# Fused eight-core decoder: finer attention steps with masks added by TensorE, head scaling on another engine, wider scan products

**Profiler page.** One profiled execution on the slowest core, in us unless ns is written; L12 is line 12 of the kernel. 1 busy time (PEld: TensorE's weight loads), 2 busy tenths in 40 slices (PEclk: granted clock), 3 DMA queues, 4 the chain that ended last, 5 costly groups with the idle time before them and its releaser, 6 DMA issues. The chain is left out here.

```text
span 822.4 us, 13214 instructions; the slowest of 8 cores (812.1 to 822.4 us)
## 1 busy us (share of the span) xinstructions
PE 736.6 (90%) x5134; PEld 560.1 (68%) x5134; DVE 576.1 (70%) x1284; ACT 354.7 (43%) x823; POOL 109.2 (13%) x67
## 2 busy tenths in 40 slices
PE   5778999989988999988888888999999999999974
PEld 3556588878878889987676666555676676676641
DVE  5786568566586999899788889975455455443287
ACT  1214436565664134432354134426446446447510
POOL 2112332000008443742000000000000000000000
PEclk9786859999999899999999999999999999999985
DMA  5740000000000000000000000000000000000000
GB/s 140 173 126 1 2 1 1 1 2 1 1 1 1 1 1 2 2 1 1 1 1 1 1 0 1 2 1 1 1 2 1 2 2 1 2 1 1 2 1 13
DMA packets 20922, 10.11 MB, mean 12 GB/s; under 512 B 5806, under 2 KB 20604, under 8 KB 20860
## 3 DMA queue, kind: packets, MB, share of 16 engines
q1 hardware_dynamic: 20860, 9.26, 4.4%
HBM read 9.00 MB, written 0.26 MB: 11 GB/s over the span
## 5 line engine op out<-in xcount | busy, mean ns | idle before, releaser
L2060 DVE CUSTOM_DVE_ANT_0 area<-ps,area 128x512 f32<-128x512 f32 (+1 forms) x128 | 81.5, 683 | 55.2 <-PE ps L1931 55.2
L2162 ACT ACTIVATE area<-ps 128x512 f32<-128x512 f32 (+1 forms) x128 | 69.8, 567 | 112.4 <-PE ps L1946 112.2
L1574 POOL TENSOR_TENSOR area<-area 128x2048 f32<-128x2048 f32 x16 | 71.7, 4499 | 174.8 <-DVE area L1479 135.4
L1946 PEld LDWEIGHTS ps<-ident,area 128*128 128x128 f32 (+1 forms) x480 | 52.6, 141 | 49.0 <-issue 26.1
L1946 PE MATMUL ps<-ident,area 128*128 128x128 f32 (+1 forms) x480 | 72.6, 281 | 6.0 <-ACT area L2153 4.7
L1960 PE MATMUL ps<-area 128*64 128x128 f32 (+1 forms) x960 | 72.4, 281 | 0.2 <-ACT area L2162 0.2
L1395 PE MATMUL ps<-ident,area 128*128 128x128 f32 x512 | 65.1, 282 | 2.9 <-DVE area L1460 2.9
L1405 PE MATMUL ps<-ident 128*128 128x128 f32 x490 | 64.3, 281 | 0.5 <-ACT kvT L1867 0.5
L1395 PEld LDWEIGHTS ps<-ident,area 128*128 128x128 f32 x512 | 61.7, 198 | 4.3 <-DVE area L1460 3.4
L1931 PE MATMUL ps<-area 64*128 64x512 f32 (+1 forms) x256 | 63.1, 589 | 1.3 <-ACT area L1887 0.7
L1405 PEld LDWEIGHTS ps<-ident 128*128 128x128 f32 x490 | 60.8, 195 | 4.6 <-issue 2.7
(11 more groups left out here) (349 smaller groups left out, 1365.2 us busy)
## 6 DMA issues: line engine op xcount, KB each, us to landing
area<-in_ctx SPq DMA_DIRECT2D x4, 768.0 KB
kvT<-in_L_ffn_Wq SPq DMA_DIRECT2D x1, 512.0 KB, 6.2
kvT<-in_L_ffn_Wk SPq DMA_DIRECT2D x1, 512.0 KB, 7.4
e_wkv<-in_L_xattn_w_kv SPq DMA_DIRECT2D x1, 512.0 KB, 6.2
f_we<-in_L_ffn_We SPq DMA_DIRECT2D x1, 512.0 KB
e_mask<-in_mask_BxS_bf SPq DMA_DIRECT2D x2, 200.1 KB, 3.6
X<-in_x SPq DMA_DIRECT2D x2, 128.0 KB, 3.4
kvT<-in_L_ffn_Wv SPq DMA_DIRECT2D x1, 256.0 KB, 7.3
```

What stands on the lines that cost most here:

```text
L1574: mark(g, "pool", g.tensor_tensor(z.e[n % 2].rearrange("p (h d e) -> p h d e", h=4, e=CE), over(z.mix[:, i, 4 * j:4 * j + 4, :].unsqueeze( ...
L1946: m = pe.transpose(ph[0:erows(t), P * (2 * (t % 2) + r):P * (2 * (t % 2) + r) + P], SE.s[n % 2][:, r, P * t:P * t + erows(t)], ident[:, :])
L2060: mark(v, "vector", v.tensor_tensor_reduce(out=z.s[n % 2][:, r, lo:hi], in0=pf[:, r, 0:hi - lo], in1=z.neg[:, lo:hi], scale=1.0, scalar=z. ...
L2162: mark(a, "scalar", a.activation(z.pT[g % E_RING][0:q, 0:len(t), :, :].rearrange("p t r q -> p (t r q)"), ph[0:q, 0:2 * P * len(t)], ACT.C ...
```

**Old kernel.**

| | us |
|---|---|
| median of 3 runs | 824.05 (820.81 to 824.85) |
| the profiled execution | 824.39 |
| span of its slowest core | 822.4 (cores 812.1 to 822.4) |
| TensorE matmul busy | 736.6 (90%) |
| VectorE busy | 576.1 (70%) |
| ScalarE busy | 354.7 (43%) |
| GpSimd busy | 109.2 (13%) |

**Computes.**

```
# A: first attention: local windows of 32, plus 64 pooled latents, gated
sc = einsum('bhnid,bhnjd->bhnij', Qb, Kw) / sqrt(8); sc = where(mask, sc, -inf)      # 16 heads
out = softmax(sc) @ Vw
lsc = einsum('bhsd,bhnd->bhsn', GQ, GK) / sqrt(8); lsc = where(lmask, lsc, -inf)    # 8 heads
rem = (softmax(lsc) @ GV) @ r_out_w
x = ln(x + (sigmoid(gl) * out + sigmoid(gr) * rem) @ w_out)
# B: slot attention over the context, 3 iterations, each with a GRU cell
# C: attention with 16 heads, values and outputs mixed from 8 experts, top 2 per head
mix_v = wsig * one_hot(sel); v = einsum('bthe,bted->bhtd', mix_v, proj_v)
attn = softmax(q * scale @ k) @ v
res = einsum('bthe,bthd,efd->bthf', mask_o, attn, Wo).sum(heads)
# D: state-space scan, 256 steps, 256 channels x 16 states
s = exp(dt * A) * s + (dt * b) * h; y = sum_n(s * c)
# E: cross attention of x over the 1601 context rows and itself, 8 heads
# F: one expert of eight per row, a relu, times its probability
```

**Change tried.** Stage A of a sequence runs in 14 steps of four heads (12 local, 2 latent), each with one bank of three in rotation; the masks, now bfloat16, are laid into the bank by a matmul with a bfloat16 identity, and the score matmul accumulates on them. The subtraction moves from GpSimd to VectorE and reads PSUM. The statistics of the context move out of stage A's generator into ones of their own (m, n). In stage C the scaling of the expert weights by the reciprocal sums moves from VectorE to ScalarE, two instructions a unit. In stage D the products of both channel halves are one instruction of 1024 elements. There are 193 filler matmuls instead of 245, and all four TURNS tables are new (not shown).

```diff
@@ -18,55 +18,52 @@
 BANK = 512
 
 
-KEEP_WARM = (245, 0)
+KEEP_WARM = (193, 0)
 
 
...
-        A_UNITS = 2 * len(QT)
+        AQ = AH // 4
+        A_STEPS = [("local", 0), ("latent", 0), ("latent", 1)] + [("local", u) for u in range(1, AQ * len(QT))]
+        A_LAST = {t: A_STEPS.index(("local", AQ * t + AQ - 1)) for t in range(len(QT))}
 
...
-        a_mask = [sb(f"a_mask{t}", [P, P]) for t in range(3)]
-        a_lmask = sb("a_lmask", [P, TT, LN])
+        ident16 = sb("ident16", [P, P], BF16)
+        a_mask = [sb(f"a_mask{t}", [P, P], BF16) for t in range(3)]
+        a_lmask = sb("a_lmask", [P, TT, LN], BF16)
...
+            def a_bank(n):
+
+                return pc[:, (n + 1) % 3, :]
+
...
+            def a_score(n):
+
+                kind, u = A_STEPS[n]
+                if kind == "latent":
+                    return a_bank(n).rearrange("p (g k) -> p g k", g=8)
+                qs, qn, ks, kn = QT[u // AQ]
+                return a_bank(n).rearrange("p (r k) -> p r k", r=4)[0:qn, :, 0:kn]
+
+            def a_scores(pe, n):
 
                 z = SA
-                qs, qn, ks, kn = QT[u // 2]
-                if u == 0:
-                    pe.wait_ge(*at("A.proj"))
-                    pe.wait_ge(*at("A.proj_a"))
-                elif u == 1:
-                    pe.wait_ge(*at("A.remT"))
+                kind, u = A_STEPS[n]
+                if n == 0:
+                    pe.wait_ge(s_pool, POSITIONS_MADE)
+                    pe.wait_ge(*marks.at("setup.ident16"))
+                    pe.wait_ge(*at("A.qT"))
+                    pe.wait_ge(*at("A.qg"))
+                elif n == 1:
+                    pe.wait_ge(*at("A.v2"))
+                    pe.wait_ge(*at("A.gqT"))
+                elif n > 2:
+                    k, m = A_STEPS[n - 3]
+                    if n - 3 == 2:
+                        pe.wait_ge(*at("A.remT"))
+                    elif n - 3 in (A_LAST[0] + 2, A_LAST[1] + 2):
+                        pe.wait_ge(*at(f"A.oT{(n - 3 - 2 - A_LAST[0]) // AQ}"))
+                    else:
+                        pe.wait_ge(*at(f"A.rem{m}" if k == "latent" else f"A.q{m}"))
+                if kind == "latent":
+                    pe.matmul(a_bank(n), ident16[:, :], over(a_lmask[:, :, :].unsqueeze(2), [P, TT, 4, LN]), start=True, stop=False)
+                    for i in range(TT):
+                        m = pe.matmul(a_bank(n)[:, 256 * i:256 * i + 256], z.gqT[32 * u:32 * u + 32, P * i:P * i + P],
+                                      z.gkT[32 * u:32 * u + 32, :, :], start=False, stop=i == TT - 1)
                 else:
-                    pe.wait_ge(*at(f"A.pT{u - 2}"))
-                    if u >= 4 and u % 2 == 0:
-                        pe.wait_ge(*at(f"A.oT{u // 2 - 2}"))
-                for g in range(2):
-                    m = pe.matmul(pa[0:qn, g, :].rearrange("p (r k) -> p r k", r=4)[:, :, 0:kn], z.qg[:, 2 * (u % 2) + g, qs:qs + qn],
-                                  z.kT[:, :, ks:ks + kn], start=True, stop=True)
-                m.then_inc(*done("tensor", f"A.s_p{u}"))
+                    qs, qn, ks, kn = QT[u // AQ]
+                    pe.matmul(a_score(n), ident16[0:qn, 0:qn], over(a_mask[u // AQ][0:qn, 0:kn].unsqueeze(1), [qn, 4, kn]), start=True, stop=False)
+                    m = pe.matmul(a_score(n), z.qg[:, u % AQ, qs:qs + qn], z.kT[:, :, ks:ks + kn], start=False, stop=True)
+                m.then_inc(*done("tensor", f"A.s_p{n}"))
+
+            def a_transposes(pe, n):
+
+                z = SA
+                kind, u = A_STEPS[n]
+                pe.wait_ge(*at(f"A.prob{n}"))
+                if kind == "latent":
+                    for c in range(4):
+                        m = pe.transpose(a_bank(n)[:, P * c:P * c + P], z.s[n % 4][:, P * c:P * c + P], ident[:, :])
+                else:
+                    qs, qn, ks, kn = QT[u // AQ]
+                    for h in range(4):
+                        m = pe.transpose(a_bank(n)[0:kn, P * h:P * h + qn], z.s[n % 4][0:qn, P * h:P * h + kn], ident[0:qn, 0:qn])
+                m.then_inc(*done("tensor", f"A.pT_p{n}"))
+
+            def a_products(pe, n):
+
+                z = SA
+                kind, u = A_STEPS[n]
+                pe.wait_ge(*at(f"A.pT{n}"))
+                if kind == "latent":
+                    for i in range(TT):
+                        for c in range(2):
+                            k = 36 * i + 18 * c
+                            m = pe.matmul(a_bank(n)[:, k:k + 18], z.pT[n % 2][:, 2 * i + c, :], z.gv[:, 2 * u + c, :, :], start=True, stop=True)
+                else:
+                    t, f = divmod(u, AQ)
+                    qs, qn, ks, kn = QT[t]
+                    for h in range(4):
+                        m = pe.matmul(a_bank(n)[0:qn, 9 * h:9 * h + 9], z.pT[n % 2][0:kn, h, 0:qn], z.v[0:kn, t, 4 * f + h, :], start=True, stop=True)
+                    if f == AQ - 1:
+                        pe.matmul(a_bank(n)[0:qn, 36:68], z.qT[:, qs:qs + qn], a_gates[:, :], start=True, stop=True)
+                        m = pe.matmul(a_bank(n)[0:qn, 68:196], z.remT[0:64, qs:qs + qn], a_ro[:, :], start=True, stop=True)
+                m.then_inc(*done("tensor", f"A.o_p{n}"))
 
             def a_turned(pe, t):
 
...
+                a_scores(pe, 1)
+                for n in range(len(A_STEPS)):
+                    yield
+                    a_transposes(pe, n)
+                    if n == 3:
+                        yield
+                        pe.wait_ge(*at("A.rem1"))
+                        m = pe.transpose(a_bank(2)[:, 0:P], z.rem, ident[:, :])
+                        m.then_inc(*done("tensor", "A.remT_p"))
+                    for t in range(len(QT) - 1):
+                        if n == A_LAST[t] + 3:
+                            yield
+                            a_turned(pe, t)
+                    if n + 2 < len(A_STEPS):
+                        yield
+                        a_scores(pe, n + 2)
+                    yield
+                    a_products(pe, n)
                 yield
                 a_turned(pe, len(QT) - 1)
                 yield
...
-            def a_maxima(v, u):
+            def a_maxima(v, n):
 
                 z = SA
-                t = u // 2
-                qs, qn, ks, kn = QT[t]
-                v.wait_ge(*at(f"A.s_p{u}"))
-                if u >= 2:
-                    v.wait_ge(*at(f"A.pT_p{u - 2}"))
-                sc = pa[0:qn, :, :].rearrange("p g (r k) -> p (g r) k", k=P)[:, :, 0:kn]
-                mark(v, "vector", v.tensor_tensor(z.s[u % 2][0:qn, :, 0:kn], sc, over(a_mask[t][0:qn, 0:kn].unsqueeze(1), [qn, AH // 2, kn]), ALU.add), f"A.sm{u}")
-                yield
-                v.wait_ge(*at(f"A.sm{u}"))
-                mark(v, "vector", v.tensor_reduce(z.mx[u % 2][0:qn, :], z.s[u % 2][0:qn, :, 0:kn], AX.X, ALU.max), f"A.mx{u}")
+                s = a_score(n)
+                q, g = s.shape[0], s.shape[1]
+                v.wait_ge(*at(f"A.s_p{n}"))
+                mark(v, "vector", v.tensor_reduce(z.mx[n % 4][0:q, 0:g], s, AX.X, ALU.max), f"A.mx{n}")
+                yield
+                v.wait_ge(*at(f"A.mx{n}"))
+                if n >= 4:
+                    v.wait_ge(*at(f"A.pT_p{n - 4}"))
+                mark(v, "vector", v.tensor_tensor(a_prob(n), s, over(z.mx[n % 4][0:q, 0:g].unsqueeze(2), s.shape), ALU.subtract), f"A.ssub{n}")
 
...
+                for n in range(2):
+                    yield
+                    yield from a_maxima(v, n)
+                for n in range(len(A_STEPS)):
+                    kind, u = A_STEPS[n]
+                    if n == 3:
+                        yield
+                        v.wait_ge(*at("A.remT_p"))
+                        mark(v, "vector", v.tensor_copy(z.remT[0:64, 0:P], a_bank(2)[0:64, 0:P]), "A.remT0")
+                        mark(v, "vector", v.tensor_copy(z.remT[0:64, P:S], a_bank(2)[64:P, 0:P]), "A.remT")
+                    for t in range(len(QT) - 1):
+                        if n == A_LAST[t] + 3:
+                            yield
+                            a_turned_vector(v, t)
+                    if n + 2 < len(A_STEPS):
+                        yield
+                        yield from a_maxima(v, n + 2)
...
-            def a_pool(g):
-
-                z = SA
-                for u in range(A_UNITS):
-                    qs, qn, ks, kn = QT[u // 2]
-                    yield
-                    g.wait_ge(*at(f"A.mx{u}"))
-                    mark(g, "pool", g.tensor_tensor(z.s[u % 2][0:qn, :, 0:kn], z.s[u % 2][0:qn, :, 0:kn],
-                                                    over(z.mx[u % 2][0:qn, :].unsqueeze(2), [qn, AH // 2, kn]), ALU.subtract), f"A.ssub{u}")
...
@@ -1486,14 +1497,9 @@
                         c_max_vector(v, n)
                     if n >= 1:
                         u = n - 1
-                        i, h = u // CQ, 4 * (u % CQ // 2) + u % 2
                         yield
                         v.wait_ge(*at(f"C.exp{u}"))
```

(190 more changed lines are left out.)

208 lines of the change are left out of this document (70 added, 138 removed), and 73 rows, old and new, of the table TURNS.

**Effect.** Faster: a run takes 2.7% less time than it did.

The changed kernel takes 801.2 us (median), against 823.1 us in the same comparison: a ratio of 0.9728, with a 95% interval from 0.9702 to 0.9755, so 21.9 us less. The profiled execution took 800.53 us. Of the changed kernel's four runs one was slow (866.9 us, the clock of one die's cores at 0.84 to 0.86); the other three took 799.8 to 801.9 us (median 800.5), and ratios and spans here are of such fast runs alone.

What follows compares the result with a forecast made beforehand. It saw different limits: TensorE, partly at low clock, in the first attention; VectorE, not alone, in the sparse attention; TensorE from 560 us. Terms: 824 - 19 - 5 - 2 = 798 us; forecast 799 us, range 783 to 816.

Steps and rivals of the forecast that it cites:

- first attention: I count 5 us: First attention: shorter chains without mask sums and GpSimd's subtraction, and three banks, win back idle time, counted as 5 us.
- the 28 mask matmuls cost TensorE 6 to 10 us: First attention: laying the masks in by 28 matmuls costs TensorE perhaps 6 to 10 us.
- of the 27 us of head scaling I count 19: Sparse attention: head scaling, 32 instructions and 27.1 us, leaves VectorE; 19 us count, as VectorE isn't alone in setting the pace.
- The premise: Sparse attention: VectorE's neighbouring instructions that read PSUM (1214 and 680 ns) aren't expected to inherit the head scaling's delay.
- TensorE can follow: Sparse attention: TensorE keeps up with the relieved VectorE, since 52 fillers fewer are 104 of 490 instructions, 13.6 us.
- scan: 2 us: Scan: two 0.676 us products become one of about 1.21 us, 4.5 us, but reads wait for both scans: 2 us.
- From 560 us on TensorE is full, outside the diff: Stretch from 560 us on: TensorE is full there, and the change doesn't touch it.
- The opposite way: First attention paced by low-clock TensorE, 15 us added; new waits eat the sparse attention's gain: 832 us; chance of slower 0.06.

**Why the prediction was right in its sum and wrong in its terms.**

The forecast was 799 us with a range of 783 to 816, and 801.2 us were measured. That the sum held is luck: it was put together from 19 us for the sparse attention, 5 for the first attention and 2 for the scan. On core 0 some 22 us were gained before both sequences were in the sparse attention, 7.8 and 9.5 us (p and q) after that, and 5.5 us were given back behind it.

**The main cause** of the 21.9 us is the shorter chain in the first attention: mask sum and GpSimd's subtraction are gone, and VectorE subtracts straight out of PSUM. With the subtraction back on GpSimd, as the only change to the stage (and GpSimd's order of pieces fitted to it), the kernel took 819.2 us, so 18 us came back, and both sequences left the slot attention behind it at 291.4 us on core 0, where the kernel before had 291.2 and the changed one 268.9. The move of the head scaling has no part in that: made alone in the old kernel it left this point at 291.2, and undone in the changed one at 269.9. In the kernel before GpSimd took 1892 ns for a unit of eight heads, behind two VectorE passes of 1214 and 1212 ns; now a step of four heads has two passes of 681 ns. The run put back 28 short subtractions where the old kernel had 12 long ones, so it shows that the new steps pay only without the hop. VectorE was also busy 5.4 us longer in it, beside GpSimd's subtractions, and no run separates this from the longer chain. What the mask sum, the finer steps and the new order each bring, no run shows either.

**Step "first attention: I count 5 us".** It was mis-sized by a factor of four: 22.3 us on core 0 when q leaves the slot attention. The first attention itself ends 23.9 us earlier for p and 9.2 us for q; the rest of q's gain comes in the slot attention, of which p had done more by then. The step counted only the idle time that shorter waits win back (7.8 us of it went) and took the clock as a given. But TensorE's granted clock, 0.75 on average from 20 to 130 us, rose to 0.98; 0.25 of 110 us are 27.5 us of full speed that had been withheld, and 2.2 us now. In the kernel before it fell to 0.50, the lower of the two levels (1.2 and 2.4 GHz), from 60 to 70 us, behind ten microseconds with TensorE busy only 6.55 (core 0, same columns):

```profile
50.00:60.00 10.00, 6.55 (x47) 4.51 (x45) 9.25 (x40) 2.22 (x5) 1.47 (x1) 0.94 0.34 54
60.00:70.00 10.00, 7.59 (x38) 6.35 (x39) 7.91 (x16) 4.01 (x10) 3.79 (x2) 0.50 0.00 0
```

What a us of withheld clock costs can be read from the changed kernel alone: on core 4 the mean of that stretch is 0.89, 9.9 us more withheld than on core 0, its first attention of q ends 9.3 us later and its span is 8.3 us longer, with the same instructions. The run with the subtraction on GpSimd points the same way: up to the end of q's slot attention TensorE worked off the same 1571 matmul records in 249.8 us instead of 235.3, and was idle 8.0 us longer. So some 14.5 of the 22.5 us lost there went with the lower clock and 8 were waits (on core 1, at a clock of 0.80, 19.8 and 4.4). This split is an estimate, since no run holds the clock fixed; by it the larger part of what the hop costs, and its removal wins, goes through the clock. The Trainium skill, page "TensorE: Matmul & The Clock Gate", section "What's actually happening", says that the throttled state is the default and that activity releases it. These runs agree in direction: 160 filler instructions in the kernel before raised the clock from 0.75 to 0.84, and taking 10.5 us of mask matmuls from the changed one lowered it from 0.98 to 0.89. Fillers are no substitute for a short chain, though: the filled kernel took 828.9 us, 5 us more than the kernel before.

**Step "the 28 mask matmuls cost TensorE 6 to 10 us".** In the trace they are busy 10.5 us, just above that range, but with the masks left out the kernel took 797.7 us, only 3.5 us less, and its median core was 3.2 us slower (793.0 against 789.8). What they cost in work is mostly paid back in clock.

**Step "of the 27 us of head scaling I count 19".** Too much. The sparse attention is 11.0 us shorter for one sequence and 9.5 us for the other, and the stretch with both in it 7.8 us. The premise held: the instructions that stay didn't inherit the delay (the product's mean is 1217 ns as before). What failed is "TensorE can follow": with the move alone in the old kernel (820.7 us, 3.2 us less) TensorE was busy 89.5 of 91 us in the stretch with both sequences, and VectorE's freed time turned into waits for it (17.7 us before the product, 5.7 until then). Leaving out 32 fillers there as well gave 819.9 us. So of the 7.8 us the move alone brought 3.1 and the thinning 1.5; the 3.2 that are left go to the order of the pieces, by elimination, and which of its details, no run shows. Undone in the changed kernel, the scaling cost 28 us (829.5 us), more than the whole change gained: what such a move is worth depends on the order around it, and neither 3 nor 28 us is "its" price.

**Step "scan: 2 us".** On core 0 it took 2.8 us less for one sequence and 3.2 us more for the other; no gain is visible, and no run isolates it.

**"From 560 us on TensorE is full, outside the diff".** That held: from the end of q's scan to the end of p's cross attention the changed kernel takes 235.7 us, and the kernel before took 234.8.

The opposite way, TensorE pacing the first attention at the low clock with 15 us more, didn't come: it is nearly full there (100.6 of 110 us on core 0), but at a clock of 0.98.

**What to carry to other kernels.**

Where TensorE has short pauses and the granted clock of the stretch is well under 1, count the withheld clock (length times one minus clock) among what a shorter chain can win; here it was 27.5 us of 110, against 17 us of visible idle time. Taking work off one engine pays only up to the next full one: read the other engines' busy time in the same stretch first, fillers included. When an edit comes with a new order of instructions, undo it inside the new order and also try it alone; here the two answers were 28 and 3 us.

**What the hardware showed that I had not expected.**

The prediction had read the scaling's mean of 853 ns as delay beside GpSimd. The single records show how that delay falls: the 128x16 elements take 174 ns at the median, and up to 4019 ns. Core 0 of the kernel before, whole span (min/median/max ns):

```profile
L1495 DVE TENSOR_TENSOR area<-area x32: 165/174/4019, 261.3 to 447.8; 128x16 f32<-128x16 f32 x32
```

The longest stands beside a GpSimd product, begins behind it at 353 us and ends with it (357.5 us):

```profile
353.49 4.02 DVE L1495 TENSOR_TENSOR area<-area 128x16 f32<-128x16 f32 x1
```

```profile
353.00 4.48 POOL L1574 TENSOR_TENSOR area<-area 128x2048 f32<-128x2048 f32 x1 [7.74 <-DVE area L1443]
```

The Trainium skill, page "SBUF — State Buffer", section "SBUF: two separate sides", says that a VectorE instruction with two SBUF inputs and a GpSimd instruction that reads SBUF use a shared pair of ports, that the one that starts first has it for its whole length, and that the other one waits. The trace agrees here; the mean of 853 ns over all 32 hid it.

The metric is set by the unluckiest core. In the changed kernel six of the eight cores of the profiled run have spans from 788.3 to 790.3 us, and one has 798.6 us with a clock of 0.963 instead of about 0.98; in two further runs the slowest core is again some 8 to 10 us over the median core (797.7 and 799.8 against 789.8). It is core 4 once and core 3 twice.
